# A vision tower of embedding, convolution, two expert layers and attention: the second expert layer finds each block's rows by one-hot products and gathers them from a table

## The chip, the cores and the metric

The kernel runs on one core of one Trainium2 chip. The metric is the time of one execution in microseconds (us), the median of several runs. TensorE is called PE, VectorE DVE, ScalarE ACT, GpSimd POOL and SyncE SP.

## What is computed

The reference takes 64 images of 96 x 96 pixels, cuts them into 36 patches each (2304 tokens of 192 numbers) and passes them through four parts, with a layer norm behind each: a dynamic convolution, a first expert layer, an attention and a second expert layer. The change is about the last:

```python
x = _layernorm(hidden_states, ln_gamma, ln_beta)
tokens = x.reshape(-1, D)                       # 2304 x 192
probs = jax.nn.softmax(tokens @ router_w, axis=-1)   # 8 experts
topw, topi = jax.lax.top_k(probs, 2)
topw = topw / jnp.sum(topw, axis=-1, keepdims=True)
gates = jnp.zeros((T, N_EXPERTS)).at[jnp.arange(T)[:, None], topi].set(topw)
h = jax.nn.silu(jnp.einsum('td,edf->etf', tokens, w1))   # 192 -> 768
y = jnp.einsum('etf,efd->etd', h, w2)                    # 768 -> 192
out = hidden_states + jnp.einsum('te,etd->td', gates, y)
```

## The kernel before

Everything is written engine by engine: each part of the network is one block of code in which PE, DVE, ACT, POOL and SP have their own list of instructions and wait for each other by semaphores. Numbers in float32 are split into two float16 halves ("hi" on ACT, "lo" on DVE), and PE multiplies the halves.

The function `experts` builds both expert layers; with `shared=True` it is the first (with a ninth expert for all tokens), with `shared=False` the second. `T` is 2304, `P` 128, `NT` = T/P = 18 tiles of tokens, `E` = 8 experts. Each token goes to two experts, which makes 4608 assignments. They are sorted by expert and cut into `NB` = 43 blocks of 128 rows, so that each block has one expert. The layer has these steps:

- **Loads and routing.** SP loads the router, `consts` and the weights of the experts (`load_weights`, 1344 KB each) into two buffers in `room`. ACT and DVE split each expert's weights into halves (`split_weights`, tile `f_w`), and a buffer is loaded again when its split is done. PE multiplies the tokens by the router, DVE makes the softmax, the two best experts (`f_sel`), each token's share, and from running sums the place `f_pos` of every assignment in the sorted order.
- **Sorting.** `f_xr` holds each assignment's row: 192 numbers, the share and the number of the assignment. POOL writes them by 36 indirect DMAs (L931) into the DRAM tensor `slots`, each row at its place. SP waits for all 36 and then loads block after block into one of six buffers `xb` (L896, L897).
- **Blocks.** A block goes through `rows_in` (PE turns its 128 rows, L1181), `rows_hi` (ACT) and `rows_lo` (DVE, L1085); `first` (PE, 192 to 768, L84 to L88), `silu` (ACT, L979); `turn` (PE, L1174), `hidden_hi` (ACT, L987), `hidden_lo` (DVE, L1099); `second` (PE, 768 to 192, L1163), `share` (DVE multiplies by the share into `ys`, L1109); and `send` (POOL writes `ys` by an indirect DMA into the DRAM tensor `sums`, at the assignment's number, L937). At the end SP reads `sums` back, and DVE adds the two results of each token.

`pipelined` puts the blocks' steps one behind the other on each engine: in turn i, PE does `rows_in` of block i+3, `first` of i+2, `turn` of i+1 and `second` of i. The other engines have the same leads. The turns that fit no loop of six are written out ("peeled"). Each engine takes its list in order, and a wait holds up all that stands behind it. Before its first block PE waits for all of the weights (`pe.wait_ge(w_split, ne)`), and SP reloads `xb` when the block that used it has been sent:

```python
def reload(n, u, q):
    sp.wait_ge(y_sent[u], 16 * (q + 1))
    load(n + R, u, q + 1)
```

All of SP's transfers go through one queue, q1. POOL's indirect DMAs go through q0.

Of the kernel before, what the change touches and what calls it, by code (L numbers as in the profile page):

```python
# [18 lines left out]
F32 = mybir.dt.float32  # L19
# [7 lines left out]
P = 128  # L27
# [3 lines left out]
T = B * L  # L31
# [91 lines left out]
def pipelined(eng, n, r, *stages):  # L123
# [9 lines left out]
    for i in range(-lead, 0):  # L133
        peeled(i)
    with eng.Fori(0, (n - lead) // r) as q:
        for u in range(r):
            for a, f in stages:
                f(r * q + u + a, (u + a) % r, q + (u + a) // r)
    for i in range((n - lead) // r * r, n):
        peeled(i)  # L140

# [463 lines left out]
def dynamic_convolution(nc, dr, h, xh, xl, ident, ones16, slots, fill):  # L605
# [4 lines left out]
    with ctx:  # L610
# [27 lines left out]
        def _(sp):  # L638
# [5 lines left out]
            clear_slots(sp, slots, fill, filled)  # L644

# [5 lines left out]
            sp.wait_ge(filled, 16 * RING)  # L651
# [159 lines left out]
def experts(nc, dr, x, h, xh, xl, idents, slots, sums, tag, hid, gated, shared, room, prepare=None, regroup=None, later=None):  # L811
# [19 lines left out]
    with ctx:  # L831
        sb, pst, sem = scope(nc, ctx, tag)
        w = sb("w", [P, ne, COLS], F16)
        wst = [room[:, u * (2 * nw + n2):(u + 1) * (2 * nw + n2)] for u in range(2)]
        rst, rh, rl = sb("rst", [P, 2, E]), sb("rh", [P, 2, E], F16), sb("rl", [P, 2, E], F16)
# [3 lines left out]
        consts = sb("consts", [P, E + NT + NB])  # L839
# [4 lines left out]
        xr = sb("xr", [P, 2, NT, ROW])  # L844
        z = xr[:].rearrange("p a t c -> p (a t c)")[:, 0:2 * NT * D].rearrange("p (t a c) -> p t a c", a=2, c=D)
# [6 lines left out]
        w_in = [sem(f"w_in{u}") for u in range(2)]  # L852
# [7 lines left out]
        spare = xr[:].rearrange("p a t c -> p (a t c)")  # L860
# [6 lines left out]
        def load_weights(sp, e):  # L867
            e_ = (e - shared) % ne
            sp.dma_start(wst[e % 2], dr[tag + "w"][e_]).then_inc(w_in[e % 2], 16)

        def first_loads(sp):
            sp.dma_start(rst[:], dr[tag + "router"]).then_inc(r_in, 16)
            sp.dma_start(consts[:], rows(dr["consts"], P)).then_inc(consts_in, 16)
            load_weights(sp, 0)
            load_weights(sp, 1)
# [10 lines left out]
        def _(sp):  # L886
            if prepare is None:
                first_loads(sp)
            for e in range(2, ne):
                sp.wait_ge(w_split, e - 1)  # L890
                load_weights(sp, e)
            sp.wait_ge(scattered, 16 * 2 * NT)
# [6 lines left out]
            for n in range(R):  # L899
                load(n, n, 0)  # L900
# [11 lines left out]
            pipelined(sp, NB - R, R, (0, reload))  # L912
# [8 lines left out]
        def _(pool):  # L921
            nc.gpsimd.memset(ones[:], 1.0)
            for a in range(2):
                nc.gpsimd.iota(xr[:, a, :, ROW - 1:ROW].bitcast(I32), pattern=[[2 * token[1], NT]], base=a, channel_multiplier=2 * token[0])
            nc.gpsimd.tensor_copy(xr[:, 1, :, 0:D], x[:]).then_inc(rows_marked, 1)
            pool.wait_ge(rows_copied, 1)
            pool.wait_ge(rows_marked, 1)
            pool.wait_ge(routed, 1)
            for t in range(NT):
                for a in range(2):  # L930
                    nc.gpsimd.indirect_dma_start(out=slots, out_offset=bass.IndirectOffsetOnAxis(ap=pos[:, a, t:t + 1], axis=0),  # L931
                                                 in_=xr[:, a, t, :], in_offset=None).then_inc(scattered, 16)
# [7 lines left out]
            pipelined(pool, NB, R, (0, send))  # L940

        @block.scalar
        def _(act):
# [13 lines left out]
            split_weights(0, 0)  # L957
            act.wait_ge(centred, 1)
            nc.scalar.activation(pr[:], lg[:], ACT.Exp).then_inc(exp_done, 1)
            nc.scalar.activation(xr[:, 0, :, 0:D], x[:], ACT.Copy).then_inc(rows_copied, 1)  # L960
            if not shared:
                for e in range(1, ne):
                    split_weights(e % 2, e // 2)
# [32 lines left out]
            pipelined(act, NB, R, (3, rows_hi), (2, silu_of(NS)), (1, hidden_hi_of(NS)), (0, spare_turn))  # L996

        @block.vector
        def _(dve):
# [20 lines left out]
            split_weights(0, 0)  # L1020
# [15 lines left out]
            order, blocks_of, block_no = consts[:, 0:E], consts[:, E:E + NT], consts[:, E + NT:]  # L1036
# [14 lines left out]
            for a, mk in ((0, m1), (1, m2)):  # L1051
                nc.vector.scalar_tensor_tensor(xr[:, a, :, D], mk[:], 1.0 / WS, rd[:], ALU.mult, ALU.mult)
# [18 lines left out]
            nc.vector.engine_nop().then_inc(routed, 1)  # L1071
# [5 lines left out]
            dve.wait_ge(rows_copied, 1)  # L1077
            if not shared:
                for e in range(1, ne):
                    split_weights(e % 2, e // 2)  # L1080
# [36 lines left out]
            pipelined(dve, NB, R, (3, rows_lo), (2, gate_of(NS)), (1, hidden_lo_of(NS)), (0, share), (0, spare_turn))  # L1117
# [8 lines left out]
        def _(pe):  # L1126
# [10 lines left out]
            pe.wait_ge(routed, 1)  # L1137
# [3 lines left out]
            def first_of(base, parts, expert):  # L1141
                def first(n, u, q):
# [4 lines left out]
                    pe.wait_ge(g_done, base + n + 1)  # L1147
                    for k in range(2):
# [29 lines left out]
            def rows_in(n, u, q):  # L1178
                pe.wait_ge(x_in[u], 32 * (q + 1))
# [8 lines left out]
            pe.wait_ge(w_split, ne)  # L1188
            pe.wait_ge(table_done, 1)
            by_block = lambda n: pe.value_load(eb[0:1, bass.ds(n, 1)], min_val=0, max_val=E - 1)  # L1190
            pipelined(pe, NB, R, (3, rows_in), (2, first_of(NS, sorted_rows, by_block)), (1, turn_of(NS)), (0, second_of(NS, by_block)))
# [67 lines left out]
def attention(nc, dr, h, h2, xx, ident, ident16, slots, sums, fill, w):  # L1259
# [605 lines left out]
```

## Time and profile before

| | us |
|---|---|
| median of 3 runs | 1297.62 (1295.67 to 1299.86) |
| the profiled execution, whole time | 1293.82 |
| its span, first to last instruction | 1292.1 |

The second expert layer begins at about 980 us of the span and its last block is sent at about 1259. A row of the trace gives the start in us from the span's start, the busy time in us, the engine, the line and operation, the output and inputs, the count, and in brackets how long the engine had been idle and what ended that. A table by windows gives for each stretch its length, each engine's busy time and instructions, TensorE's granted clock (1.00 is full speed, 0.50 half), the busy share of the 16 DMA engines and the GB/s that they moved.

### The profile page before, as it was taken

The numbers are of one execution on the slowest core, as the hardware profiler recorded it, in microseconds if no ns is written. First come the engines' busy times: TensorE is split into PE (matmuls) and PEld (weight loads), VectorE is DVE, ScalarE is ACT, GpSimd is POOL, SyncE is SP. The second block draws the span as 40 slices with busy tenths as digits, with TensorE's granted clock in tenths as the row PEclk, the third lists the DMA queues.
The fourth block names the chain that finished last, engine by engine and source line by source line (L and its number), as shares of the span: only waits on it lengthen the run. The fifth ranks groups of instructions, "written<-read, shape, count | busy, mean of one in ns | idle before, by whom it ended". The sixth has DMA issues, their size and how long they took to land. (4 is left out here: it accounts for less than half of the span.)

```text
span 1292.1 us, 25358 instructions
## 1 busy us (share of the span) xinstructions
PE 910.4 (70%) x8625; PEld 651.9 (50%) x8626; DVE 801.6 (62%) x1389; ACT 569.1 (44%) x1030; POOL 513.2 (40%) x495
## 2 busy tenths in 40 slices
PE   7875639348879999914688888887961009999980
PEld 6872225235545666613355555556751006777760
DVE  6967867676744444755278888889863533333335
ACT  2462210235533333415477777775554214444430
POOL 0133127527202222336455566654783661222221
PEclk9995559759989999957588889998795558999995
DMA  8406000215653222136000000000003531222215
GB/s 238 139 16 147 13 1 0 91 55 169 220 184 90 58 57 57 49 116 132 1 2 2 2 2 2 2 2 2 2 1 130 207 126 43 55 52 54 54 41 168
DMA packets 61641, 89.85 MB, mean 70 GB/s; under 512 B 19037, under 2 KB 53313, under 8 KB 59129
## 3 DMA queue, kind: packets, MB, share of 16 engines
q1 hardware_dynamic: 53696, 73.11, 19.6%
q0 software_dynamic: 7584, 15.62, 3.4%
q8 instruction: 53, 0.87, 0.3%
q14 instruction: 27, 0.22, 0.1%
q10 hardware_dynamic: 281, 0.04, 0.0%
HBM read 60.65 MB, written 27.69 MB: 68 GB/s over the span
## 5 line engine op out<-in xcount | busy, mean ns | idle before, releaser
L937 POOL DMA_INDIRECT sums<-f_ys,f_xb x86 | 85.1, 989 | 333.5 <-DVE f_ys L1109 313.7
L1099 DVE TENSOR_TENSOR f_gl<-f_pt,f_gh 128x512 f16<-128x512 f32 (+1 forms) x104 | 82.8, 796 | 117.5 <-ACT f_gh L987 117.5
L1163 PE MATMUL f_py<-f_w,f_gh 128*128 (+1 forms) x1004 | 118.8, 247 | 6.6 <-DVE h L1104 4.7
L931 POOL DMA_INDIRECT slots<-f_xr,f_pos x72 | 78.3, 1087 | 63.2 <-DVEq L1071 41.9
L1093 DVE SCALAR_TENSOR_TENSOR f_g<-f_ph,f_act 128x512 f32<-128x512 f32 x61 | 42.0, 689 | 91.1 <-ACT f_act L976 91.1
L1163 PEld LDWEIGHTS f_py<-f_w,f_gh 128*128 128x128 f16 x1004 | 88.2, 98 | 10.1 <-DVE f_gl L1099 4.9
L1695 POOL TENSOR_TENSOR at_qsl<-at_qs,at_qsh 128x864 f16<-128x864 f32 x32 | 58.3, 1822 | 79.4 <-ACT at_qsh L1525 62.1
L976 ACT ACTIVATE f_act<-f_ph 128x512 f32<-128x512 f32 x61 | 36.4, 597 | 119.4 <-PE f_ph L88 119.1
L1174 PE MATMUL f_pt<-ident,f_g 128*128 128x128 f32 x502 | 72.1, 273 | 12.1 <-DVE f_gl L1099 12.1
L987 ACT ACTIVATE f_gh<-f_pt 128x512 f16<-128x512 f32 (+1 forms) x104 | 71.3, 686 | 13.2 <-PE f_pt L1174 13.2
L1174 PEld LDWEIGHTS f_pt<-ident,f_g 128*128 128x128 f32 x502 | 60.6, 141 | 29.9 <-DVE f_g L1093 14.2
L1699 POOL TENSOR_TENSOR at_sm<-at_sm,at_rs 72x864 f32<-72x864 f32 x32 | 56.9, 1779 | 41.6 <-DVE at_rs L1623 41.6
L1181 PE MATMUL f_px<-ident,f_xb 128*128 128x128 f32 x86 | 24.4, 283 | 67.9 <-DMA f_xb<-slots 65.9
L1691 POOL TENSOR_TENSOR at_ss<-at_ss,at_sq 128x288 f32<-128x288 f32 x80 | 64.0, 801 | 17.3 <-ACT at_sq L1507 9.1
L84 PE MATMUL f_ph<-f_w,f_xsh 128*128 x172 | 62.4, 363 | 10.3 <-issue 6.9
L968 ACT ACTIVATE f_xsh<-f_px 128x256 f16<-128x256 f32 x86 | 33.0, 384 | 81.6 <-PE f_px L1182 81.6
L85 PE MATMUL f_ph<-f_w,f_xsl 128*128 x172 | 61.8, 359 | 0.0
L86 PE MATMUL f_ph<-f_w,f_xsh 128*128 x172 | 61.8, 359 | 0.0
L87 PE MATMUL f_ph<-f_w,f_xsh 128*128 x172 | 61.7, 359 | 0.0
L88 PE MATMUL f_ph<-f_w,f_xsl 128*128 x172 | 61.6, 358 | 0.0
L1163 PE MATMUL f_py<-f_w,f_gl 128*128 (+1 forms) x502 | 58.8, 247 | 0.0
L800 PE MATMUL dc_banks<-dc_prod,ident 128*128 128x384 f32 x126 | 43.9, 506 | 19.4 <-DVE dc_prod L754 19.4
(390 smaller groups left out, 2887.2 us busy)
## 6 DMA issues: line engine op xcount, KB each, us to landing
room<-in_f_w SPq DMA_DIRECT2D x9, 1408.0 KB, 7.1
room<-in_f_w SPq DMA_DIRECT2D x8, 1344.0 KB, 7.2
pp_x<-in_x SPq DMA_DIRECT2D x18, 480.0 KB, 3.5
f_xb<-slots SPq DMA_DIRECT2D x86, 96.0 KB, 1.9
slots<-fill SPq DMA_DIRECT2D x10, 679.0 KB, 13.7
f_xr<-sums SPq DMA_DIRECT2D x4, 1152.0 KB, 7.1
pp_wl<-in_tok_w SPq DMA_DIRECT2D x5, 720.0 KB, 14.7
f_xb<-slots SPq DMA_DIRECT2D x86, 33.0 KB, 1.9
```

What stands on the lines that cost most here:

```text
L84: nc.tensor.matmul(out, xh[:, 0], ah, start=start, stop=False)
L85: nc.tensor.matmul(out, xl[:, 0], ah, start=False, stop=False)
L86: nc.tensor.matmul(out, xh[:, 0], al, start=False, stop=False)
L87: nc.tensor.matmul(out, xh[:, 1], b, start=False, stop=False)
L88: return nc.tensor.matmul(out, xl[:, 1], b, start=False, stop=True)
L931: nc.gpsimd.indirect_dma_start(out=slots, out_offset=bass.IndirectOffsetOnAxis(ap=pos[:, a, t:t + 1], axis=0), in_=xr[:, a, t, :], in_offs ...
L937: nc.gpsimd.indirect_dma_start(out=sums, out_offset=bass.IndirectOffsetOnAxis(ap=xb[u][:, ROW + DB - 1:ROW + DB].bitcast(I32), axis=0), in ...
L987: nc.scalar.activation(gh[:, u % 2], pt[:].rearrange("p (m q) -> p m q", m=nm), ACT.Copy).then_inc(gh_done, 1)
L1099: TT(gl[:, u % 2], pt[:].rearrange("p (m q) -> p m q", m=nm), gh[:, u % 2], ALU.subtract).then_inc(gl_done, 1)
L1163: ins = nc.tensor.matmul(py[:, 0:D], a[:, v, k, :], w[:, e, o + k * D:o + (k + 1) * D], start=(j == 0 and k == 0), stop=(j == 2 and k == n ...
L1174: ins = nc.tensor.transpose(pt[:, k * P:(k + 1) * P], g[v][:, k * P:(k + 1) * P], ident[:])
L1691: nc.gpsimd.tensor_tensor(to, to, sq[k % NM - 1][:], ALU.add).then_inc(sq_used, 1)
```

## The change

In the second layer the rows are no longer scattered into `slots`. A DRAM tensor `table` has one row per assignment in the order of the tokens: the 192 numbers, then 64 of them once more, the share and the number (258 numbers, 1032 bytes). SP writes the 192 numbers at once (two DMAs, `h` to `table`, 2304 pieces of 768 bytes each), and the last 66 when DVE has the shares (two more, `f_xr` to `table`, 2304 pieces of 264 bytes each). DVE makes from `f_pos` one-hot tables (`right` by block, `left` by row in the block, both in the memory of `f_xr`), POOL multiplies one of them by the tile's number, and PE multiplies them in 36 products of 86 columns (L1291); the result says for each row of each block which assignment stands there (`f_place`). POOL then fills `xb` by one indirect DMA per block from `table` (`gather`, L1019), five blocks ahead of the `send` of a block.

```diff
+            def gather(n, u, q):
+                if q:
+                    pool.wait_ge(y_sent[u], 16 * q)
+                nc.gpsimd.indirect_dma_start(out=xb[u][:], out_offset=None, in_=table,
+                                             in_offset=bass.IndirectOffsetOnAxis(ap=place[:, n:n + 1], axis=0)).then_inc(x_in[u], 16)
+
+            if shared:
+                pipelined(pool, NB, R, (0, send))
+            else:
+                unrolled(NB, R, (0, send), (R - 1, gather))
...
+                pool.wait_ge(table_in, 64)
+                pool.wait_ge(placed, 1)
...
             def first_loads(sp):
                 sp.dma_start(rst[:], dr[tag + "router"]).then_inc(r_in, 16)
                 sp.dma_start(consts[:], rows(dr["consts"], P)).then_inc(consts_in, 16)
                 load_weights(sp, 0)
+            if not shared:
+                for a in range(2):
+                    sp.dma_start(table_rows[:, :, a, 0:D], x[:]).then_inc(table_in, 16)
                 load_weights(sp, 1)
...
+                load_weights(sp, 2)
+                load_weights(sp, 3)
+                sp.wait_ge(rows_copied, 1)
+                sp.wait_ge(rows_marked, 1)
+                sp.wait_ge(routed, 1)
+                for a in range(2):
+                    sp.dma_start(table_rows[:, :, a, D:D + ROW - P], xr[:, a]).then_inc(table_in, 16)
+                for e, done in ((4, 1), (5, 2), (6, 5), (7, 6)):
+                    sp.wait_ge(w_split, done)
+                    load_weights(sp, e)
...
+                ch.link(TT(right[:, :, :, 0, :].rearrange("p a t n -> p (a t) n"), repeat(counted[:, 0:NB], 2 * NT), spread(pos_f[:, 0], NB), ALU.is_equal))
+                dve.wait_ge(codes_set, 3)
+                for a in range(2):
+                    ins = nc.vector.tensor_scalar(right[:, a, :, 1, :], right[:, a, :, 0, :], codes[:, a:a + 1], None, ALU.mult)
+                ins.then_inc(mask_set, 1)
+                for a in range(2):
+                    for b in range(2):
+                        t = slice(b * HT, (b + 1) * HT)
+                        TT(left[:, a, t, :], repeat(counted[:, NB:], HT), spread(pos_f[:, 1, a * NT:(a + 1) * NT][:, t], P), ALU.is_equal).then_inc(left_set, 1)
...
                     pe.wait_ge(g_done, base + n + 1)
+                    if not shared:
+                        pe.wait_ge(w_split, n + 1 if type(n) is int and n < E else E)
...
+                pipelined(dve, NB, R, (3, rows_lo), (1, hidden_lo_of(NS)), (0, share), (3, next_expert), head=1)
```

The splits of the weights: four buffers are there at first (two of them lie in the part of `f_w` that the last experts' halves fill later). ACT splits experts 0 to 3 ahead of the blocks; DVE splits expert 0 only when `f_place` is made, and experts 1 to 7 one per turn behind `share` (`next_expert`); ACT splits 4 to 7 the same way. DVE no longer splits expert 0 ahead of the routing. PE waits for a block's expert only; so that expert n is never needed before block n, every expert gets at least one block (a -1 in `consts` in place of a 0). Elsewhere: `table`'s rows for padding are cleared during the dynamic convolution (1536 rows of 768 and 264 bytes, behind the clearing of `slots`), and the second clearing of `slots`, in the attention, is gone. `pipelined` takes `head=1` to write out one more loop's worth of turns.

How POOL's list changes. Before, from the end of its preparations through the first loop over blocks (L931 is the scatter into `slots`, L937 is `send`):

```order
L922 MEMSET f_ones 128x144
L924 IOTA f_xr 128x18 x2
L925 COPY f_xr<-h 128x18x192
L931 DMA slots<-f_xr,f_pos 5504x194 x36
L135 UNCONDITIONAL_BRANCH
L135 ISA
L937 DMA sums<-f_ys,f_xb 5376x192
L935 REGISTER_ALU
L937 DMA sums<-f_ys,f_xb 5376x192
```

In the changed kernel the same place (L1019 is `gather`, L1013 `send`):

```order
L998 CAST f_none<-f_none_i 128x48
L1000 CAST f_counted<-f_consts 128x171
L1005 TENSOR_TENSOR f_xr<-f_xr,f_tiles 128x18x43 x2
L1019 DMA f_xb<-table,f_place 128x258 x5
L1013 DMA sums<-f_ys,f_xb 5376x192
L1019 DMA f_xb<-table,f_place 128x258
L1013 DMA sums<-f_ys,f_xb 5376x192
L1019 DMA f_xb<-table,f_place 128x258
```

The 36 scatters are gone; five gathers stand in their place, and from then on each gather stands behind a send. The gather behind the send of block i is that of block i+5.

How SP's list for the layer changes. Before, up to the first block's loads (L869 is `load_weights`):

```order
L872 DMA f_rst<-in_f_router 128x16
L873 DMA f_consts<-in_consts 128x69
L869 DMA room<-in_f_w 128x2688 x8
L896 DMA f_xb<-slots 128x192
L897 DMA f_xb<-slots 128x66
```

In the changed kernel, the whole layer up to the reading of `sums` (L915 writes the 192 numbers, L942 the last 66, L904 is `load_weights`):

```order
L910 DMA f_rst<-in_f_router 128x16
L911 DMA f_consts<-in_consts 128x197
L904 DMA room<-in_f_w 128x2688
L915 DMA table<-h 128x18x192 x2
L904 DMA room<-in_f_w 128x2688
L904 DMA f_w<-in_f_w 128x2688 x2
L942 DMA table<-f_xr 128x18x66 x2
L904 DMA room<-in_f_w 128x2688 x4
L973 DMA f_xr<-sums 128x6x384 x3
```

The table's wide pieces stand behind the first weights, its narrow pieces behind the first four; no block is loaded by SP.

DVE's list before, at the end of the preparations and the beginning of the loop (L1012 to L1014 are one expert's split):

```order
L1076 CAST f_eb<-f_ebf 1x43
L1012 SCALAR_TENSOR_TENSOR f_w<-room,f_w 128x768
L1013 SCALAR_TENSOR_TENSOR f_w<-room,f_w 64x768
L1014 SCALAR_TENSOR_TENSOR f_w<-room,f_w 128x1152
L1012 SCALAR_TENSOR_TENSOR f_w<-room,f_w 128x768
```

In the changed kernel, among the first turns (L1127 to L1129 are one expert's split, L1227 `rows_lo`, L1241 `hidden_lo`, L1251 `share`):

```order
L1227 TENSOR_TENSOR f_xsl<-f_px,f_xsh 128x256
L1241 TENSOR_TENSOR f_gl<-f_pt,f_gh 128x768
L1251 TENSOR_SCALAR f_ys<-f_py,f_xb 128x192
L1127 SCALAR_TENSOR_TENSOR f_w<-room,f_w 128x768
L1128 SCALAR_TENSOR_TENSOR f_w<-room,f_w 64x768
L1129 SCALAR_TENSOR_TENSOR f_w<-room,f_w 128x1152
L1227 TENSOR_TENSOR f_xsl<-f_px,f_xsh 128x256
```

Before, the splits followed each other and the last stood ahead of the first `rows_lo`; now seven of the eight stand between the blocks' steps, one per turn.

## Rows read from the trace of the kernel before

**Rows 1.** The second expert layer by windows.

```profile
1007.00:1062.00 55.00, 0.00 (x0) 0.00 (x0) 24.07 (x25) 12.68 (x10) 42.86 (x36) 0.50 0.53 189
...
1170.00:1220.00 50.00, 48.33 (x418) 38.17 (x416) 19.37 (x36) 21.99 (x46) 11.12 (x12) 1.00 0.20 53
```

**Rows 2.** The timeline of POOL and PE from routing to the first block.

```profile
1007.87 1.09 POOL L931 DMA_INDIRECT slots<-f_xr,f_pos  x1 [24.34 <-DVEq L1071]
...
1023.67 2.04 POOL L931 DMA_INDIRECT slots<-f_xr,f_pos  x1 [0.31 <-issue]
...
1060.44 0.96 POOL L931 DMA_INDIRECT slots<-f_xr,f_pos  x1 [0.30 <-issue]
...
1065.39 0.45 PE L1181 MATMUL f_px<-ident,f_xb 128*128 128x128 f32 x1 [63.79 <-DMA f_xb<-slots]
```

**Rows 3.** The timeline of DVE and ACT through routing and the splits.

```profile
991.03 0.96 DVE L1012 SCALAR_TENSOR_TENSOR f_w<-room,f_w 128x768 f16<-128x768 f32 x1 [7.27 <-ACT f_w L951]
...
994.25 0.30 DVE L1022 TENSOR_SCALAR f_lg<-f_ph 128x144 f32<-128x144 f32 x1
...
1006.78 0.17 DVE L1070 CAST f_pos<-f_m 128x18 int32<-128x18 f32 x1
...
1008.37 0.94 DVE L1012 SCALAR_TENSOR_TENSOR f_w<-room,f_w 128x768 f16<-128x768 f32 x1
...
1010.29 1.36 DVE L1014 SCALAR_TENSOR_TENSOR f_w<-room,f_w 128x1152 f16<-128x1152 f32 x1
...
1044.57 1.48 ACT L950 ACTIVATE f_w<-room 128x1536 f16<-128x1536 f32 x1 [6.50 <-DMA room<-in_f_w]
```

**Rows 4.** The blocks: first and last `share`; count, ns min/median/max, first and last start.

```profile
L1109 DVE TENSOR_SCALAR f_ys<-f_py,f_xb x43: 406/408/418, 1079.6 to 1257.5; 128x192 f32<-128x192 f32 x43
```

**Rows 5.** Windows: a weight load; the clearing of slots in the convolution; after it; out's rows.

```profile
982.00:984.00 2.00, 0.19 (x7) 0.19 (x8) 1.14 (x2) 0.21 (x1) 1.53 (x1) 0.50 0.48 136
984.00:986.00 2.00, 2.00 (x82) 2.00 (x79) 0.00 (x0) 0.00 (x0) 0.00 (x0) 0.50 0.98 383
...
108.00:122.00 14.00, 7.66 (x41) 4.17 (x42) 13.71 (x10) 1.65 (x5) 5.98 (x4) 0.50 1.14 224
...
124.00:126.00 2.00, 2.00 (x13) 1.20 (x12) 1.97 (x2) 0.48 (x2) 0.00 (x0) 0.50 0.02 3
...
1288.00:1290.00 2.00, 0.00 (x0) 0.00 (x0) 0.00 (x0) 0.00 (x0) 0.00 (x0) 0.50 1.01 319
```

**Rows 6.** Groups of instructions (page): count, busy us and mean ns; idle before.

```profile
L1163 PE MATMUL f_py<-f_w,f_gh 128*128 (+1 forms) x1004 | 118.8, 247 | 6.6 <-DVE h L1104 4.7
L1695 POOL TENSOR_TENSOR at_qsl<-at_qs,at_qsh 128x864 f16<-128x864 f32 x32 | 58.3, 1822 | 79.4 <-ACT at_qsh L1525 62.1
```

**Rows 7.** Indirect transfers of the layer, median us from issue to landing.

```profile
sums<-f_ys,f_xb POOLq DMA_INDIRECT x43, 2.3
slots<-f_xr,f_pos POOLq DMA_INDIRECT x36, 3.1
```

**Rows 8.** The timeline over the beginning of one turn in the steady stretch.

```profile
1152.65 0.96 DVE L1099 TENSOR_TENSOR f_gl<-f_pt,f_gh 128x768 f16<-128x768 f32 x1 [2.57 <-ACT f_gh L987]
...
1152.98 0.27 PE L1181 MATMUL f_px<-ident,f_xb 128*128 128x128 f32 x1
...
1153.53 0.41 DVE L1109 TENSOR_SCALAR f_ys<-f_py,f_xb 128x192 f32<-128x192 f32 x1
...
1153.85 0.33 PE L84 MATMUL f_ph<-f_w,f_xsh 128*128 x1 [0.48 <-issue]
...
1154.73 0.96 POOL L937 DMA_INDIRECT sums<-f_ys,f_xb  x1 [3.22 <-DVE f_ys L1109]
```

**Rows 9.** SP's next transfer in the convolution, behind the clearing.

```profile
138.92 0.54 SPq L649 DMA_DIRECT2D dc_v<-dc_v  x1
```

**Rows 10.** Windows of 4 us in the attention.

```profile
762.00:766.00 4.00, 1.83 (x37) 1.30 (x37) 3.05 (x4) 2.64 (x4) 3.50 (x4) 0.95 0.00 0
766.00:770.00 4.00, 4.00 (x62) 2.64 (x58) 2.81 (x5) 3.35 (x5) 0.56 (x1) 0.50 0.02 4
```

More of the change, by code:

```diff
@@ L120, with pipelined @@
 SPENT = []
[L123 removed]
+def pipelined(eng, n, r, *stages, head=0):
     lead = max(a for a, _ in stages)
@@ L602, in _, with dynamic_convolution @@
                     ins.then_inc(t_done, 1)
-def dynamic_convolution(nc, dr, h, xh, xl, ident, ones16, slots, fill):
+def dynamic_convolution(nc, dr, h, xh, xl, ident, ones16, slots, table, fill):
     ctx = ExitStack()
@@ L851, in experts @@
         ys = [sb(f"ys{u}", [P, D]) for u in range(R)]
-        w_in = [sem(f"w_in{u}") for u in range(2)]
+        w_in = [sem(f"w_in{u}") for u in range(len(wst))]
         (w_split, w_hi, r_in, r_hi, r_ready, l_done, l_out, link, centred, exp_done, both_done, rank_done, consts_in) = (
@@ L897, in load @@
                 sp.dma_start(xb[u][:, D:D + ROW - P], slots[at, P:ROW]).then_inc(x_in[u], 16)
-            for n in range(R):
-                load(n, n, 0)
+            if shared:
+                for n in range(R):
+                    load(n, n, 0)
             if regroup is not None:
@@ L922, in _ @@
             nc.gpsimd.memset(ones[:], 1.0)
+            last = xr.shape[3] - 1
             for a in range(2):
[L924 to L929, printed above, removed]
+                nc.gpsimd.iota(xr[:, a, :, last:last + 1].bitcast(I32), pattern=[[2 * token[1], NT]], base=a, channel_multiplier=2 * token[0])
@@ L1076, in _ @@
             nc.vector.tensor_copy(eb[:], ebf[:]).then_inc(table_done, 1)
[L1077 to L1080, printed above, removed]
+            if shared:
+                dve.wait_ge(rows_copied, 1)
+            else:
+                dve.wait_ge(found_done, 1)
+                ch.link(nc.vector.tensor_copy(found[:], py[:, 0:2 * NB].rearrange("p (k n) -> p k n", k=2)))
+                ch.link(nc.vector.scalar_tensor_tensor(empty[:], found[:, 1], 0.0, none[:, 0:NB], ALU.is_equal, ALU.mult))
+                ch.link(nc.vector.scalar_tensor_tensor(found[:, 0], found[:, 0], 2.0 * P, found[:, 1], ALU.mult, ALU.add))
+                ch.link(nc.vector.scalar_tensor_tensor(found[:, 0], found[:, 0], -1.0, empty[:], ALU.add, ALU.add))
+                nc.vector.tensor_copy(place[:], found[:, 0]).then_inc(placed, 1)
+                split_expert(0)
             def rows_lo(n, u, q):
@@ L1136, in _ @@
             nc.tensor.matmul(ph[0][1][:, 0:E * NT], ones16[:], cols, start=True, stop=True).then_inc(rank_done, 1)
-            pe.wait_ge(routed, 1)
+            if shared:
+                pe.wait_ge(routed, 1)
+            else:
+                pe.wait_ge(mask_set, 1)
+                pe.wait_ge(right_set, 2)
+                for a in range(2):
+                    for t in range(NT):
+                        if t % HT == 0:
+                            pe.wait_ge(left_set, 2 * a + t // HT + 1)
+                        ins = nc.tensor.matmul(py[:, 0:2 * NB], left[:, a, t, :], right[:, a, t, :, :], start=(a == t == 0), stop=(a == 1 and t == NT - 1))
+                ins.then_inc(found_done, 1)
             sorted_rows = lambda n, v: (xsh[:, v], xsl[:, v])
@@ L1256, in hooks, with attention @@
         return {"sync": sync, "scalar": hi, "vector": lo}
-def attention(nc, dr, h, h2, xx, ident, ident16, slots, sums, fill, w):
+def attention(nc, dr, h, h2, xx, ident, ident16, sums, w):
     ctx = ExitStack()
@@ L1763, in build @@
         h2 = stack.enter_context(nc.sbuf_tensor("h2", [P, NT, D], F32))
-        attention(nc, dr, h, h2, xx, ident, ident16, slots, sums, fill, at_w)
+        attention(nc, dr, h, h2, xx, ident, ident16, sums, at_w)
         recycle_semaphores(nc)
-        experts(nc, dr, h2, h, xh, xl, idents, slots, sums, "f1_", HID1, False, 0, room)
+        experts(nc, dr, h2, h, xh, xl, idents, slots, table, sums, "f1_", HID1, False, 0, room)
         normalise(nc, h, h, "n5_", out=out.rearrange("t p d -> p t d"))
```

180 lines of the change are left out of this document (137 added, 43 removed).

## Prediction

> **What bounds the kernel now.** I read the second expert layer by windows first. In 1007 to 1062 us PE does nothing, DVE and ACT are mostly idle, and POOL is busy 42.9 of 55 us; from the steady stretch on PE is busy 48.3 of 50 at full clock [rows 1]. So the layer is a preparation that POOL sets and then blocks that PE sets. The timeline of POOL and PE shows the first [rows 2]: the scatters run from 1007.87 to 1061.40, one each 1.27 us or more, and PE's first turn of rows stands at 1065.39 after 63.8 us of waiting. The timeline of DVE says what comes ahead and what is beside [rows 3]: the places are known at 1006.95, and the last expert's weights are with ACT at 1044.57, so the weights end well ahead of 1065. For the blocks, the row of `share` gives (1257.5 - 1079.6) / 42 = 4.24 us per block [rows 4].
>
> **The new preparation.** Two paths end in the first gather.
>
> Path one, the places. DVE no longer splits expert 0 ahead of the logits. That split waited for its weights and ended with the logits' row at 994.25, while the router's products end by 986.5 (82 of the 90 are in the window 984 to 986 [rows 5]). So the routing comes 7.8 us earlier, the places at 999.2. Then DVE: three small steps of 0.2 each (as the 0.17 of the cast); one compare of 1548 numbers, two scalings of 774, four compares of 1152. By 0.94 for 768 and 1.36 for 1152 [rows 3] these are 1.8 + 1.9 + 5.4, so 9.7 with the small ones: 1008.9. If half-precision operands ran at double pace it would be 5.1. POOL's two multiplications of 774 run beside the four compares, 1.6 each by 1.82 for 864 [rows 6]. PE's 36 products of 86 columns are at most 0.12 each by 118.8 / 1004, for 192 columns mostly at full clock [rows 6], 0.24 at half, 8.5 us in all; three quarters of them go beside the compares. With the block table (1.4, before at the same place) and five small steps the places for the gathers are ready at about 1012, at worst 1016.
>
> Path two, the table. SP's queue takes its transfers in order. The first weights start at about 983 (share 0.48 in 982 to 984, then 383 GB/s [rows 5]): 1.38 MB (1344 KB) in 3.5, until 986.5. The wide pieces are 4608 rows of 768 bytes, 3.54 MB. Two rows price them: the clearing of `slots` writes rows of 776 bytes at 224 GB/s, the output writes 768 at 319 [rows 5]. Table rows begin at multiples of 1032 bytes, as uneven as those of `slots` (776), so I take 224: 15.8 us (11.1 at the other). Three more weights, 10.5: until 1012.8. The narrow pieces, 4608 rows of 264 bytes, have no row of their kind. Lower end: by bytes at 224 GB/s, 1.22 MB, 5.4. Upper end: by pieces, as 776-byte ones take 3.5 ns each, 16.0. I take 12, nearer to the upper end, since the two write rows differ by more than their bytes do, so a piece costs something by itself. They end at 1024.8 (1013.5 to 1029), and the landing is seen some 1.4 later, as a send of 2.3 is 0.96 of POOL and 1.34 of transfer [rows 6, 7, 8].
>
> The Trainium skill (DMA: Bandwidth & Descriptors, Specifications) says that a transfer below 512 bytes falls short of line rate because it becomes a read-modify-write; by that the upper end would be the likelier one, 4 us later. No row before shows such writes.
>
> So path two decides, by 14 us. Gather at 1027.0 (0.8 for POOL to take up a wait, as from 1153.94 to 1154.73 [rows 8]), its rows 2.4 later, PE at 1029.5. Gain: 1065.4 - 1029.5 = **36** (32 to 47).
>
> **The first blocks.** The splits are woven in. DVE's work per block is 0.96 + 0.41 + 0.41 [rows 8] and one split is 3.28 (1008.37 to 1011.65 [rows 3]): 5.1, and 5.5 with the waits between, against 4.24. ACT's split is 1.48 and, by its pace, 1.1 more. The splits of 1 to 3 fall in the filling of the pipeline (1065.4 to 1079.6, 14.2 us, PE at half clock), where DVE has room; I give them 1. The four behind blocks 0 to 3 stretch their turns by 1.3 each, 5. ACT's split of expert 4 waits for DVE's fourth, and POOL's descriptors take 2.04 in place of 0.96 while DVE splits [rows 2]: 2. Experts 6 and 7 are loaded on splits that end 7 to 8 us before ACT wants them, about what a load takes. Sum **8** (5 to 12).
>
> **The steady blocks.** Here is a new ring. Before, SP loads a block's rows two turns ahead or more. Now the gather for block i+5 stands on POOL behind the send of block i, which waits for `share` of i; and PE turns the rows of i+5 at the start of turn i+2, with only turn i+1 between it and the end of second(i). From PE's turn of rows at 1152.98: `share` ends at 1153.94, POOL begins the send at 1154.73 [rows 8], 1.75 later than PE. The gather begins 1.27 behind it (the scatters' pace, [rows 2]) and lands 2.3 to 2.5 after its beginning: a send of 128 rows lands in 2.3 [rows 7], the gather's rows are a third longer. With 0.15 for PE to see it: L = 1.75 + 1.27 + 2.4 + 0.15 = 5.57 from the end of turn i to the earliest start of turn i+2. With C for PE's own work in a turn, two turns cannot take less than L + C. C is 4.24, and up to 4.5 when PE comes from a wait, since the 0.5 of "issue" ahead of `first` [rows 8] is no longer hidden. (5.57 + 4.35) / 2 = **4.95 per block**, 0.71 more. Bounds: L 5.2 and C 4.24 give 4.72; L 6.3 (a landing of 3.1 as the scatters' under load [rows 7]) and C 4.5 give 5.4. It holds for the turns that DVE does not set, 35 of them (the last three gather nothing): **25** (17 to 41).
>
> The Trainium skill (DMA: Bandwidth & Descriptors, Anatomy of one DMA) puts most of a transfer's fixed 2 us in the receipt from the memory written, HBM the slowest. By that the gather, which writes SBUF, would land sooner than the send: 0.4 sooner would take 0.2 from each block, 7 us.
>
> **Costing nothing.** Clearing `table` adds 1536 pieces, by 3.5 ns 5.4 us, behind a clearing that ends by 124 [rows 5]; SP's next transfer is at 138.92 [rows 9], so 9 us of cover are left, and without it the convolution would wait 5. The second clearing in the attention has nothing behind it on its queue. The longer `consts` are 128 pieces of 788 bytes, under 1 us beside the routing. The tail is as before.
>
> **Sum.** -36 + 8 + 25 = -3. The profiled execution took 1293.8, the median is 3.8 above it; against the median 1297.6 that is 1294.6, against the profiled one 1290.8. I say **1293**.
>
> **The rivals.**
> - *The gather ring is slack* (lands before PE asks, or the send goes quicker): blocks stay at 4.24 to 4.45, -36 + 8 + 4 = -24, 1272. For it: POOL is busy 11 of 50 us. Against: the sum of four measured pieces. Chance 0.17.
> - *The ring is longer* (this is the slower one): it decides from 5.04 us per block on, where 35 x 0.80 eats the 28 left. Its place is the landing of the gather; at 5.3 per block 35 x 1.06 = 37, +9, 1306. For it: scatters under load land at 3.1. Chance 0.25.
> - *The table is late or early*: pieces of 264 bytes at the upper end +5, wide pieces at 319 GB/s -5. It moves the sum within -8 to +2. It is part of the forecast.
> - *PE's clock falls*, as PE now waits every turn: in the attention 46% busy in 4 us (1.83 of 4.00) was followed by 0.50 [rows 10]. The blocks would keep PE at 4.3 of 4.95, 86%, so I expect none but at the first four. If a third of the blocks ran at half clock (turns of 8 us), +40, 1333. Chance 0.06.
> - *The change doesn't do what it says*, that is, the blocks begin no earlier because expert 0 or the products hold them: the places would have to come 40 us late. Chance 0.02.
>
> The forecast has 0.50; its own range is 1285 to 1302.
>
> **How the numbers follow.** A measurement tells about 0.3%, 3.9 us: faster is below 1293.7, slower above 1301.5. The forecast's half is split 0.26 / 0.18 / 0.06, since its centre lies at the edge; the slack ring is 0.17 faster; the longer ring 0.04 same and 0.21 slower; the clock and the last give 0.05 slower, 0.03 same. Sum: faster 0.43, same 0.25, slower 0.32. The range takes in the slack ring's centre nearly and the longer ring's: 1274 to 1311.
>
> **What the changed profile would show.** PE's first turn of rows about 36 us earlier; the writes of the table as SP's last thing ahead of POOL's first gather; `share` rows 5.5 us apart for the first four and then about 4.95; PE's waits on DMA at the turn of rows, 0.6 us in each turn, where there were none; PE busy about 86% with the clock at 1.00. I am wrong if PE never waits for `f_xb` (slack ring), if the distance of the sends is over 5.1, or if the first gather does not begin between 1016 and 1031.

## The result and the profile after

| | median of runs | lowest to highest | runs | profiled execution | its span |
|---|---|---|---|---|---|
| before | 1296.64 us | 1289.07 to 1299.86 | 4 | 1293.82 | 1292.1 |
| after | 1313.95 us | 1310.79 to 1317.87 | 4 | 1310.79 | 1309.1 |

The ratio after to before is 1.0146, 95% interval 1.0116 to 1.0177: slower by 17 us. The forecast was 1293 with a range of 1274 to 1311, so the time lies outside it, on the slow side. What the profile shows is the ring of gathers that the prediction described, but longer than it was priced.

The layer begins at 978.1 in the profile after and at 980.1 in that of before. The timeline of POOL and PE from the routing to the first block of the kernel after (columns as in [rows 2]):

```profile
998.96 5.01 POOL L1005 TENSOR_TENSOR f_xr<-f_xr,f_tiles 128x774 f16<-128x774 f16 x2 [15.88 <-DVE f_xr L1202]
1024.47 1.07 POOL L1019 DMA_INDIRECT f_xb<-table,f_place  x1 [20.50 <-DMA table<-f_xr]
...
1027.65 0.44 PE L1338 MATMUL f_px<-ident,f_xb 128*128 128x128 f32 x1 [20.32 <-issue]
```

POOL waits for the table's last write, its first gather stands at 1024.47, and PE turns rows at 1027.65 in place of 1065.39 [rows 2]: 37.7 us earlier (35.7 if each is counted from its layer's start). The start came as forecast. DVE's timeline over the same stretch, which answers to [rows 3], shows that the places were not what it waited for:

```profile
982.95 0.31 DVE L1138 TENSOR_SCALAR f_lg<-f_ph 128x144 f32<-128x144 f32 x1 [2.66 <-PE f_ph L88]
...
996.23 1.77 DVE L1199 TENSOR_TENSOR f_xr<-f_counted,f_pos_f 128x1548 f16<-128x1548 f16 x1
...
998.72 7.74 DVE L1207 TENSOR_TENSOR f_xr<-f_counted,f_pos_f 128x1152 f16<-128x1152 f16 x4
...
1008.72 0.19 DVE L1221 CAST f_place<-f_found 128x43 int32<-128x43 f32 x1
```

The places are ready at 1008.9, 15.6 us ahead of the first gather. Now the blocks. The tile `f_xb` of the kernel after, with count, ns (shortest, median, longest), first and last start; below them what ended the idle time of the engines that use it (total us, times), and the time from a transfer's issue to its landing (shortest, median, longest):

```profile
L1338 PE MATMUL f_px<-ident,f_xb x43: 272/323/476, 1027.7 to 1259.6; 128*128 128x128 f32 x43
L1251 DVE TENSOR_SCALAR f_ys<-f_py,f_xb x43: 407/409/419, 1042.5 to 1274.2; 128x192 f32<-128x192 f32 x43
L1013 POOL DMA_INDIRECT sums<-f_ys,f_xb x43: 969/987/1002, 1043.7 to 1275.5; - x43
...
  DMA f_xb<-table,f_place: 45.5, 29
...
DMA to landing us min/median/max: 2.3/2.7/8.0
```

The row of `share` (L1251, before L1109) answers to [rows 4]: (1274.2 - 1042.5) / 42 = 5.52 us per block in place of 4.24. Of the 37.7 us by which the layer's blocks began earlier, the last `share` has none left: it stands at 1274.2 against 1257.5, 16.7 us later. The waits of the steady stretch, 1080 to 1262, of the kernel after (who waited for what: total us, times, longest):

```profile
PE f_px L1338 <- DMA f_xb<-table,f_place: 23.6, 19, 1.6
PEld f_ph L84 <- issue: 19.3, 30, 0.9
```

PE waits for a gather at 19 turns of rows; from 1110 on that is every second one, about 1.55 each time. The second row is time ahead of `first` in which the profile shows nothing that PE waited for. Windows of the kernel after, with the columns of [rows 1]: the filling, and the steady stretch.

```profile
1056.00:1064.00 8.00, 4.82 (x19) 2.80 (x20) 3.74 (x4) 1.31 (x4) 1.89 (x2) 0.57 0.27 106
1080.00:1260.00 180.00, 144.22 (x1180) 111.44 (x1178) 54.50 (x97) 64.63 (x132) 62.66 (x64) 0.97 0.14 42
```

PE is busy 144.2 of 180 us, 80%, where it was 97% [rows 1]. One turn of the ring, from the timeline of the kernel after:

```profile
1137.79 0.41 DVE L1251 TENSOR_SCALAR f_ys<-f_py,f_xb 128x192 f32<-128x192 f32 x1
...
1139.02 0.99 POOL L1013 DMA_INDIRECT sums<-f_ys,f_xb  x1 [4.19 <-DVE f_ys L1251]
...
1140.31 0.97 POOL L1019 DMA_INDIRECT f_xb<-table,f_place  x1 [0.30 <-issue]
...
1143.19 0.32 PE L1338 MATMUL f_px<-ident,f_xb 128*128 128x128 f32 x1 [1.57 <-DMA f_xb<-table,f_place]
...
1144.28 0.33 PE L84 MATMUL f_ph<-f_w,f_xsh 128*128 x1 [0.65 <-issue]
...
1148.05 0.27 PE L1338 MATMUL f_px<-ident,f_xb 128*128 128x128 f32 x1
```

PE's turn ends about 0.55 ahead of `share`, at 1137.24 (in [rows 8] `share` starts at 1153.53, and PE turned rows, the mark of a turn's end, at 1152.98; PE's own turn of rows in this ring stands at 1137.25). From there to 1143.19, when the gather's rows let PE go on, are 5.95 us: that is L, the time from the end of a turn to the earliest start of the next but one. From 1143.19 to the next turn of rows, which waits for nothing, are 4.86: that is C, PE's own work in a turn, after a wait. L + C = 10.8 for two turns, 5.40 per block. The issues of transfers in the steady stretch (median us to landing), which answer to [rows 7]:

```profile
sums<-f_ys,f_xb POOLq DMA_INDIRECT x32, 2.3
f_xb<-table,f_place POOLq DMA_INDIRECT x32, 2.8
```

### The profile page after: what moved, and what is told of

Same layout as the page of the kernel before. It is cut to its first block and busy times, and to the rows that moved or that the text cites. A ratio compares the mean times of both kernels' runs of the same rounds, so it can differ in the third digit from the quotient of the medians.

```text
span 1309.1 us, 25134 instructions
## 1 busy us (share of the span) xinstructions
PE 921.8 (70%) x8661; PEld 656.6 (50%) x8662; DVE 814.3 (62%) x1404; ACT 567.5 (43%) x1030; POOL 517.9 (40%) x511
## 5 line engine op out<-in xcount | busy, mean ns | idle before, releaser
L1013 POOL DMA_INDIRECT sums<-f_ys,f_xb x86 | 86.3, 1003 | 329.8 <-DVE f_ys L1251 329.8
L1241 DVE TENSOR_TENSOR f_gl<-f_pt,f_gh 128x512 f16<-128x512 f32 (+1 forms) x104 | 82.8, 796 | 121.7 <-ACT f_gh L1088 121.7
L1331 PE MATMUL f_pt<-ident,f_g 128*128 128x128 f32 x502 | 75.0, 281 | 11.9 <-DVE f_gl L1241 11.9
L1331 PEld LDWEIGHTS f_pt<-ident,f_g 128*128 128x128 f32 x502 | 63.3, 146 | 30.2 <-DVE f_g L1235 14.2
L84 PE MATMUL f_ph<-f_w,f_xsh 128*128 x172 | 63.3, 368 | 19.4 <-issue 17.3
L1227 DVE TENSOR_TENSOR f_xsl<-f_px,f_xsh 128x256 f16<-128x256 f32 x86 | 36.1, 420 | 48.7 <-ACT f_xsh L1069 48.6
L86 PE MATMUL f_ph<-f_w,f_xsh 128*128 x172 | 62.7, 365 | 0.0
L87 PE MATMUL f_ph<-f_w,f_xsh 128*128 x172 | 62.6, 364 | 0.0
```

Source lines behind the costliest of these rows:

```text
L84: nc.tensor.matmul(out, xh[:, 0], ah, start=start, stop=False)
L86: nc.tensor.matmul(out, xh[:, 0], al, start=False, stop=False)
L87: nc.tensor.matmul(out, xh[:, 1], b, start=False, stop=False)
L1013: nc.gpsimd.indirect_dma_start(out=sums, out_offset=bass.IndirectOffsetOnAxis(ap=xb[u][:, ROW + DB - 1:ROW + DB].bitcast(I32), axis=0), in ...
L1241: TT(gl[:, u % 2], pt[:].rearrange("p (m q) -> p m q", m=nm), gh[:, u % 2], ALU.subtract).then_inc(gl_done, 1)
L1331: ins = nc.tensor.transpose(pt[:, k * P:(k + 1) * P], g[v][:, k * P:(k + 1) * P], ident[:])
```

## The experiments

The theory from here on: every gather behind the send of the block that just ended closes a ring through POOL and PE, and each pair of turns costs L + C. Its rival: the blocks are slow for other reasons (transfers of 1032 bytes beside the sends, the splits among the turns, the clock), and the order on POOL's queue does not matter. The experiments fall into two groups that ran on different chips. The kernel before, run beside each, had medians of 1295.5 (the gather ahead, the narrow pieces ahead, all splits ahead, the kernel before with a late split) and 1296.3 (one turn later, the register, both, one weight ahead).

### The gather ahead of the send

```
-                unrolled(NB, R, (0, send), (R - 1, gather))
+                unrolled(NB, R, (R - 1, gather), (0, send))
```

The gather of block i+5 then stands behind the send of block i-1 and not behind that of i.

> The changed kernel with one thing altered: on GpSimd the gather of block i+5 stands ahead of the send of block i, no longer behind it. Ring theory (the gather waits on its queue for the send, which waits for share; two turns last L + C = 5.95 + 4.86): the gather then waits only for the send of block i-1 to have landed, is back 1.5 us or more before PE asks, and the blocks go at about 4.3 us in place of 5.5. 35 blocks x 1.2 = 42, and 3 to 5 more since PE's clock has no reason left to fall: 1314 - 45 = 1269, 27 below the kernel before. Rival (the indirect read from DRAM, or two indirect DMAs per block on GpSimd, are too slow by themselves): the order makes no difference, blocks stay at 5.3 or more, 1305 to 1314. Second rival (the splits among the first turns and the clock are the loss): at most 6 of the 17 us come back, 1308.

Measured: 1267.04 us (1263.94 to 1270.87, 4 runs), ratio to before 0.9785 (0.9748 to 0.9822), 28 faster than the kernel before. The tile `f_xb` of this kernel, and its window 1080 to 1220:

```profile
L1338 PE MATMUL f_px<-ident,f_xb x43: 272/273/448, 1028.3 to 1215.6; 128*128 128x128 f32 x43
L1251 DVE TENSOR_SCALAR f_ys<-f_py,f_xb x43: 406/408/419, 1043.3 to 1230.1; 128x192 f32<-128x192 f32 x43
...
  DMA sums<-f_ys,f_xb: 68.3, 37
```

```profile
1080.00:1220.00 140.00, 134.30 (x1168) 106.92 (x1166) 52.22 (x97) 63.48 (x130) 61.96 (x64) 1.00 0.18 54
```

(1230.1 - 1043.3) / 42 = 4.45 per block, with the first turns in it; PE is busy 134.3 of 140 us at full clock. The 35 intervals behind the first four last 152.2 us in all, where after has 192.6 and before 150.3. The same transfers and the same splits are there, so the rival falls. POOL now waits 68 us over 37 gathers until the send before has landed and given its buffer back, and in the steady stretch it costs nothing that can be seen: this wait has a whole turn of cover. One line in another order is worth 47 us against the kernel after.

### The gather one turn later still

```
-                unrolled(NB, R, (0, send), (R - 1, gather))
+                unrolled(NB, R, (0, send), (R - 2, gather))
```

If the ring is L + C over two turns, with one turn less of lead it is L + C in every turn.

> The changed kernel with the gather one block nearer: behind the send of block i stands the gather of block i+4, not i+5. Ring theory: the gather is then asked for in the very next turn, so that every turn lasts L + C by itself in place of two turns sharing it: 5.95 + 4.86 = 10.8 us per block at full clock, and up to 14 if PE, busy a third of the time, drops to half clock. The block stage grows by 36 x 5.3 = 190 us or more: 1500 us, up to 1620. Rival (DRAM or GpSimd throughput sets 5.4 us per block): unchanged, 1314.

Measured: 1584.67 us (one run). One turn from its timeline:

```profile
1200.97 0.41 DVE L1251 TENSOR_SCALAR f_ys<-f_py,f_xb 128x192 f32<-128x192 f32 x1
1202.20 0.99 POOL L1013 DMA_INDIRECT sums<-f_ys,f_xb  x1 [10.54 <-DVE f_ys L1251]
1203.49 0.97 POOL L1019 DMA_INDIRECT f_xb<-table,f_place  x1 [0.30 <-issue]
...
1206.43 0.47 PE L1338 MATMUL f_px<-ident,f_xb 128*128 128x128 f32 x1 [5.81 <-DMA f_xb<-table,f_place]
...
1213.82 0.42 DVE L1251 TENSOR_SCALAR f_ys<-f_py,f_xb 128x192 f32<-128x192 f32 x1
```

From one `share` to the next 12.85 us (12.5 on average): 5.46 from `share` to PE, and 7.4 from there to the next `share`, where one ring of the kernel after at full clock would have 5.4 (4.86 and the 0.55 ahead of `share`). The sum L + C, 10.8, is what the theory gave; the rest goes with the clock: the window 1080 to 1220 of this kernel has PE busy 73.1 of 140 us at a granted clock of 0.72, half of the time at 1.2 GHz.

```profile
1080.00:1220.00 140.00, 73.12 (x398) 48.29 (x398) 22.84 (x37) 24.82 (x46) 21.55 (x22) 0.72 0.06 19
```

So the ring with less lead costs twice here: the wait, and the granted clock, which is low behind the waits.

### PE's register read ahead of its wait

`first` reads its expert's number from `f_eb` into a register behind the turn of rows. In this kernel it is read ahead of the wait for the rows:

```
+                def expert_ahead(n, u, q):
+                    known[0] = by_block(n)
...
+                pipelined(pe, NB, R, (2, expert_ahead), (3, rows_in), (2, first_of(NS, sorted_rows, lambda n: known[0])),
```

> The changed kernel with one thing altered: PE loads the register with the expert's number for first ahead of its wait for the gathered rows, no longer between the turned rows and first. Theory that this load is what makes a turn 4.86 in place of 4.2 us when PE comes from a wait (0.65 of issue ahead of first): C falls by 0.5, two turns by 0.5, 35 blocks x 0.25 = 9 us: 1305. Rival (the issue gap is the time that the rows take through ACT and DVE, or the matmuls' own start): no change, 1312 to 1316.

Measured: 1299.94 us (1295.88 to 1304.83, 10 runs), 14 below after, and ratio to before 1.0028 (1.0009 to 1.0048). A waited turn and the next from its timeline:

```profile
1147.15 0.32 PE L1338 MATMUL f_px<-ident,f_xb 128*128 128x128 f32 x1 [1.57 <-DMA f_xb<-table,f_place]
...
1147.47 0.34 PE L84 MATMUL f_ph<-f_w,f_xsh 128*128 x1
...
1151.50 0.32 PE L1338 MATMUL f_px<-ident,f_xb 128*128 128x128 f32 x1
```

`first` begins 0.32 behind the turn of rows where it began 1.09 behind it, and C after a wait is 4.35, not 4.86. Half of those 0.5 us times 35 blocks are 9; the medians are 14 apart. The same profile shows most of the rest. A turn that did not wait, with its `share`:

```profile
1131.31 0.33 PE L1338 MATMUL f_px<-ident,f_xb 128*128 128x128 f32 x1
...
1131.58 0.41 DVE L1251 TENSOR_SCALAR f_ys<-f_py,f_xb 128x192 f32<-128x192 f32 x1
```

`share` starts 0.27 behind PE's turn of rows and not 0.55, for the register read and 0.33 us of issue time now stand between the end of the turn before and the turn of rows. So L, counted as above, is shorter too, 5.76 from the turn of rows at 1141.39 to 1147.15. Two turns take 10.1 where after takes 10.8, which over 35 blocks is 12 us; and one stretch at half clock fewer in the steady blocks (two, at 1084 and 1249, where after has three) is 1 to 2. In the two profiles the 35 intervals are 179.2 and 192.6 us, 13.4 apart.

### Both

The gather ahead of the send, with the register read ahead as well.

> Both: the gather ahead of the send and the register loaded ahead. PE has no wait left for the rows, and its issue gap ahead of first is mostly hidden in its queue: at most the 0.15 us per block that is left of it in the kernel before, 0 to 6 us below 1267. Rival: the wait of the register load now stands ahead of the turned rows and costs the same there, 1267.

Measured: 1269.06 us (1267.40 to 1275.76, 6 runs), ratio to before 0.9793 (0.9763 to 0.9822), no better than the first alone. As far as these runs can tell, the register read costs only where PE comes from a wait.

### The narrow pieces ahead of three weights

On top of the gather ahead of the send, SP writes the table's narrow pieces ahead of the weights of experts 1 to 3:

```
-                load_weights(sp, 2)
-                load_weights(sp, 3)
...
                     sp.dma_start(table_rows[:, :, a, D:D + ROW - P], xr[:, a]).then_inc(table_in, 16)
+                for e in range(1, 4):
+                    load_weights(sp, e)
```

> As the kernel with the gather ahead of the send, and on SP's queue the table's narrow pieces (264 bytes) stand ahead of the weights of experts 1 to 3, behind the wait for the shares. Theory that the table's transfers set the first gather: it begins three weight loads earlier, 10 us (1024.5 to about 1014), and the time falls by 7 to 10 against that kernel, to about 1261. Rival (the weights of expert 1, 2 and 3 now arrive last and the first blocks wait for them): the first gather comes early, but PE waits for the splits, and the time is the same within 3 us.

Measured: 1265.51 us (1263.16 to 1268.88, 4 runs), 1.5 below the version without it, within what can be told, as the expectation's rival had it. POOL and DVE in its timeline:

```profile
1018.05 1.07 POOL L1020 DMA_INDIRECT f_xb<-table,f_place  x1 [9.98 <-DMA table<-f_xr]
...
1032.90 0.42 DVE L1228 TENSOR_TENSOR f_xsl<-f_px,f_xsh 128x256 f16<-128x256 f32 x1 [16.69 <-ACT f_xsh L1070]
```

The first gather stands 35.9 us after the layer's start, 9.3 sooner than without the edit (45.2). But the gathers move beside the weights behind them, on the same DMA engines, and take 7.0 us to land, PE turns rows at 1024.8, and `rows_lo` waits until 1032.9, for ACT stands at the splits of experts 1 to 3, whose weights are late. The first `share` stands 65.2 behind the layer's start, without the edit 63.4. The earlier table buys a start that the weights take back.

### One weight ahead, two behind

Between the two: the narrow pieces behind weight 1 and ahead of 2 and 3, and ACT splits experts 2 and 3 among the first turns, not ahead of them:

```
-                if type(n) is int and 4 <= n + 1 < E:
+                if type(n) is int and 2 <= n + 1 < E:
...
-                for e in range(4):
+                for e in range(2):
```

> As the kernel with the gather ahead of the send; the table's narrow pieces stand behind the weights of expert 1 and ahead of those of 2 and 3, and ACT splits 2 and 3 among the first turns too, so that it does not stand waiting for them ahead of the first rows. Theory that the table sets the start and that the run with the narrow pieces still earlier lost its gain to ACT's wait for weights: the first gather comes 7 us earlier than with the gather ahead alone, PE follows, 1267 - 6 = 1261. Rival (the queue is full either way, and what the table gives the weights take back): 1264 to 1268.

Measured: 1274.52 us (1268.32 to 1275.73, 4 runs): the expectation failed by 13. The kernel is 7.5 slower than the one without the edit, which ran on the other chip, and 5.5 slower than the kernel with both edits, which ran beside it and differs by the register read as well. Two windows, and DVE in the filling:

```profile
1012.00:1016.00 4.00, 0.00 (x0) 0.00 (x0) 3.33 (x4) 1.56 (x2) 0.00 (x0) 0.50 1.39 95
1016.00:1020.00 4.00, 0.00 (x0) 0.00 (x0) 0.00 (x0) 0.00 (x0) 0.00 (x0) 0.50 1.39 98
```

```profile
1041.26 0.96 DVE L1127 SCALAR_TENSOR_TENSOR f_w<-f_w 128x768 f16<-128x768 f32 x1 [4.24 <-ACT f_w L1048]
```

The first gather stands 43.8 behind the layer's start. That is only 1.4 sooner than in the kernel with the gather ahead alone (45.2), though two weights less, 7 us by the prediction's price, stand ahead. But the kernels of this group have a longer stage of weights and table whatever their order on POOL. With three weights ahead, the first gather of the kernel with both edits stands 50.2 behind the layer's start (985.35 in its profile):

```profile
1035.54 1.07 POOL L1019 DMA_INDIRECT f_xb<-table,f_place  x1 [24.12 <-DMA table<-f_xr]
```

In the kernels with one turn less of lead and with the register read ahead it is 49.7 and 49.1, against 45.2 to 46.4 in after and in the two kernels of the other group that have three weights ahead. Within its own group the edit starts the gathers 5.3 to 6.4 sooner, about what two weights cost. Why this stage differs between the groups is not shown. The gain is lost behind it: the gathers land in 6.8 (median of the first six) where it was 2.9, and ACT's split of expert 2, now behind ACT's steps for the first blocks, holds DVE for 4.24. The first `share` is 19.9 behind PE's first turn of rows, not 15.0.

### All splits ahead of the blocks

On top of the gather ahead of the send, ACT and DVE split all eight experts ahead of the first block:

```
-                for e in range(4):
+                for e in range(8):
                     split_expert(e)
...
-                split_expert(0)
+                for e in range(8):
+                    split_expert(e)
```

> As the kernel with the gather ahead of the send, but ACT and DVE split all eight experts ahead of the first block; each block still waits for its own expert on PE alone. If waiting block by block is worth what the parts say: DVE cannot begin the blocks before its last split, at about 1055 in place of 1028, and the first four turns lose their stretching (11 us): 27 - 11 = 16 slower than that kernel, about 1285. Rival (the splits among the blocks cost as much as they give): within 4 us of it.

Measured: 1280.06 us (1277.54 to 1281.51, 4 runs), ratio to before 0.9875 (0.9846 to 0.9905). The row of `share` (L1252 here):

```profile
L1252 DVE TENSOR_SCALAR f_ys<-f_py,f_xb x43: 406/408/419, 1066.2 to 1245.1; 128x192 f32<-128x192 f32 x43
```

The blocks take 178.9 us, as before's 177.9 [rows 4], against 186.8 with the splits among them; but they begin 22.9 later in the profile, 21.0 counted from the layer's start. Weaving the splits in costs 8 of the blocks' time and is worth 13 in all.

### The kernel before with expert 0's split behind the routing

In the kernel before, and nothing else of the change:

```
-            split_weights(0, 0)
+            if shared:
+                split_weights(0, 0)
...
-                for e in range(1, ne):
+                for e in range(ne):
```

> The kernel before, with one part of the change alone: DVE and ACT split expert 0 of the second layer behind the routing in place of ahead of it. Theory: the logits no longer wait for weights, the places come 7.8 us earlier, and since the scatters set the start, the blocks begin 7 to 8 us earlier: 1296.6 - 7.5 = 1289. Rival (the weights, now loaded in another rhythm, end last): no gain or a loss, 1296 to 1300.

Measured: 1287.09 us (1284.86 to 1290.34, 8 runs), ratio to before 0.9942 (0.9924 to 0.9961). POOL's first scatter:

```profile
998.06 1.09 POOL L931 DMA_INDIRECT slots<-f_xr,f_pos  x1 [16.51 <-DVEq L1073]
```

It stands 19.9 after the layer's start at 978.1, before 27.8 (1007.87 - 980.1, [rows 2]): 7.8 sooner, and the whole kernel is about 8 faster. So 8 us could be had in the kernel before by this alone, without the table or the gathers. In the kernel after these 8 are slack, as its places are ready 15.6 ahead of the table.

## Why the prediction was wrong

Worked out in the two profiles from row to row, the sum is -37.7 (start) + 0.6 (from PE's first turn of rows to the first `share`: 14.8 against 14.2) + 11.5 (the next four: 29.4 against 17.9) + 42.3 (the other 35 intervals: 192.6 against 150.3), +17 in all; the spans differ by 17.0. The prediction had -36, +8 and +25. What it put at nothing shows no cost: the layer begins 2.0 earlier in the profile after than in that of before.

- **The start: right.** 36 was predicted, 37.7 measured, 35.7 counted from the layer's start. The table decided, not the places, by 15.6 where 14 was said. The prices inside were partly off, where it cost nothing. POOL's multiplications took 2.5 each, not 1.6. Of the four compares of 1152 numbers two took 1.35, as priced, and two 2.64, so that their mean is 1.94 (ns, shortest, median, longest):

```profile
L1207 DVE TENSOR_TENSOR f_xr<-f_counted,f_pos_f x4: 1346/1994/2643, 998.7 to 1005.1; 128x1152 f16<-128x1152 f16 x4
```

  The last, at 1005.1, when POOL had finished at 1004.0, is one of the short ones; whether the two engines hold each other up wasn't tried.
- **The narrow pieces: right.** In the window rows of the kernel with one weight ahead they move at 95 to 98 GB/s, with no others beside them; 1.22 MB at 97 are 12.5 us, where the prediction took 12. That is 2.7 ns per piece against 3.5 for the pieces of 776 bytes. The Trainium skill (DMA: Bandwidth & Descriptors, Specifications) says that below 512 bytes a transfer falls short of line rate by a read-modify-write. The trace agrees as to the rate, less than half of the 224 GB/s of [rows 5]; whether a read-modify-write is the reason no run shows. The upper end of 16 us, 4 us later, did not come.
- **The first blocks: the splits right, the ring left out.** 8 was predicted, 11.5 came. The splits alone cost what was said: with the gather ahead of the send the first four intervals are 24.9 against 17.9 before, 7.0 more, and all of the blocks together take 7.9 less without splits among them. The other 4.5 are the ring, which the step did not have. One of the four intervals is 11.15 us: PE's turn of rows in it comes at 1059.03, after 4.38 us of waiting for this gather:

```profile
1051.02 1.92 POOL L1019 DMA_INDIRECT f_xb<-table,f_place  x1 [0.30 <-issue]
```

  It landed 8.0 us after its issue, the longest of all, while the DMA engines moved 430 GB/s (1050 to 1052), mostly a weight load; and behind the wait the granted clock was 0.50 (1058 to 1062; 0.57 in the window 1056 to 1064).
- **The steady blocks: the step that failed.** "(5.57 + 4.35) / 2 = 4.95 per block, 0.71 more" was mis-sized: 5.40 by the rows of one ring, 5.50 over all 35 blocks, 42 us in place of 25. It is two errors of one sign. L was 5.95, not 5.57: the gather lands in 2.8, not 2.4. That is 0.2 per block, 7 us. C after a wait was 4.86, not 4.35: the prediction knew that the issue time ahead of `first` is no longer hidden, put it at the 0.5 that [rows 8] show and took half of the range, while the full price came (`first` begins 1.09 behind the turn of rows, where it begins 0.5 behind it in a turn that doesn't wait, 1148.05 to 1148.55, and 0.87 in [rows 8]). That is 0.25 per block, 9 us, the larger of the two. The kernel with the register read ahead shows this term: C is 4.35 there, and the time 14 lower.
  These 16, the 4 of the clock (next point), and 2 less because the 35 intervals before are 4.29 us each and not 4.24, are about the 17 by which the step is off.
- **The clock: wrong in kind, small in size.** "I expect none but at the first four" did not hold. Windows of the kernel after, around a wait of 1.56 us at 1154:

```profile
1154.00:1156.00 2.00, 1.41 (x7) 0.76 (x8) 0.42 (x1) 0.39 (x1) 1.60 (x2) 0.92 0.14 48
1156.00:1159.00 3.00, 3.00 (x13) 2.16 (x12) 0.00 (x0) 0.87 (x2) 0.36 (x1) 0.50 0.18 45
1159.00:1162.00 3.00, 3.00 (x30) 2.46 (x29) 1.71 (x3) 1.20 (x2) 0.00 (x0) 0.99 0.00 0
```

  In 3 us PE does 13 matmuls at a granted clock of 0.50 (1.2 GHz), and 30 in the next 3 at 0.99 (2.4 GHz). Three such stretches, at 1156, 1190 and 1234, make up the rest from 5.40 to 5.50, some 4 us. With the gather ahead of the send the steady clock is 1.00 throughout.
- **The landing of the gather.** The Trainium skill (DMA: Bandwidth & Descriptors, Anatomy of one DMA) puts most of a transfer's fixed cost into the receipt from the memory written, with HBM the slowest. From this the prediction drew that a gather, which writes SBUF, would land sooner than a send. The rows say 2.8 against 2.3, the other way round, and the measurement decides: the 7 us that this would have given back were 7 us the other way. It does not test the receipt by itself, as the gather's rows are also a third longer and come out of HBM.
- **The rivals.** The longer ring came true past its own threshold, 5.04 per block, but its named place, the landing, gave only 7 us of the miss. The larger part, C after a wait, was not in it, and it was priced at 5.3. The slack ring is false: PE waits at every second turn. The kernel with the gather ahead of the send shows what a slack ring would have been: 1267, against 1272 predicted for it.

What stays open: why the stage of weights and table is 3 to 5 us longer in one group of kernels, and why the clock fell behind three of the waits and not behind the others. All splits' weaving was tried with the faster ring alone.

## What to carry to other kernels

When a load is moved from its own queue to one that also sends results, write down the ring that it closes: the end of turn i, the send, the load behind it, its landing, the turn that needs it. If that is longer than the turns between, the time per turn is (L + C) divided by the turns that share it (two here, one with less lead), and the first cure to try is the order of the two on the queue, which here was worth 47 us, where no other edit gained more than 14. And PE, once it waited, showed costs that its busy rows did not have: issue time ahead of `first`, and stretches at half clock.

## What the runs showed of the hardware

- An indirect gather of 128 rows of 1032 bytes from HBM lands in 2.8 us, a scatter of 128 rows of 768 bytes in 2.3; among weight loads the gather takes 7.0, once 8.0. On POOL's queue one follows the other at 1.25 to 1.38 us.
- In the kernel after, with a wait of about 1.55 us in every second turn and PE busy 144.2 of 180 us, the mean granted clock was 0.97, with three stretches of some 3 us at half clock. With a wait of 5.8 us in every turn and PE busy 73.1 of 140 us it was 0.72. Without waits for gathers, PE busy 134.3 of 140 us, it was 1.00.
- Pieces of 264 bytes, 1032 bytes apart, were written to HBM at 95 to 98 GB/s, 2.7 ns each.
- Half-precision compares of 1152 numbers on DVE took 1.35 us (two of them) and 2.64 (the other two) while POOL multiplied for part of the time, at 2.5 for 774 numbers.
